# Second norm's row scaling on GpSimd, gate folded into the expert sum, last head's low parts shared evenly, gates rounded one and a half heads earlier

## The chip, the core and the metric

The kernel runs on one core of a Trainium2 chip. The core has TensorE (matmuls and transposes, PE in the profile), VectorE (DVE), ScalarE (ACT), GpSimd (POOL) and SyncE (SP), which here issues every DMA. Each engine takes its own instructions in the order of the program and waits on semaphores for the others. The metric is the device time of one execution in microseconds (us).

## The reference

One transformer block on x of 2048 tokens by 128 features, with 16 heads of 64 and 8 experts of 512 hidden units. A modulation vector gives six rows of 128: shifts sa and sb, scales ca and cb, gates ga and gb.

```python
ga = (2 * (ga >= 0) - 1) * jnp.maximum(jnp.abs(ga), 0.25)
gb = (2 * (gb >= 0) - 1) * jnp.maximum(jnp.abs(gb), 0.25)
h = layernorm(x) * (1 + ca) + sa
x = x + ga * attention(h)        # causal, rotary, position slopes, 16 heads, output projection + b_out
h = layernorm(x) * (1 + cb) + sb
weights = sigmoid(h @ Wg + bg);  weights = weights * (weights > 0.5)
expert_out[e] = relu(h @ W1[e] + b1[e]) @ W2[e] + b2[e]
x = x + gb * sum_e weights[:, e] * expert_out[e]
```

Nearly every product is made from high and low parts (high is the value rounded to the matmul's type, low is what the rounding left), so that three matmuls stand for one exact product.

## The kernel before

**Attention.** The 16 heads run one after another in slots (`slot`), each in 18 pairs p of score strips. For pair p TensorE scores (`score`, L1164 and L1167) three pairs ahead, ScalarE takes the exponential twice (`exponentiate`, L866 to f16 `prob_hi` and L867 to f32 `prob`), and the low part `prob_lo` = `prob` - `prob_hi` of each of the 36 strips is made by `weights_low` (L459): 30 strips on GpSimd, 6 on VectorE, as the list `LOW_BY` says. TensorE then weighs the values with both parts (`weigh`, L1194 to L1198). ScalarE may not overwrite a buffer before its low part is done, and is two pairs ahead of TensorE's weighing. In the same slots TensorE computes the scores of the next head a second time for its row maxima (`max_bank`, L1140), VectorE reduces them (L592), and at p = 13 the maxima are turned (`turn_maxima`, L1151), negated (`negate`, L603, into `negm`) and sent by a DMA into a row of `Qx`, for which the next head's first `score` waits (it stands at p = 15). The last two heads have no projection of later heads beside them, the last one no maxima either.

**The last head (the sixteenth)** also prepares the output projection at three pairs, `OUTPUT_AT` = [6, 8, 11]. At 6 TensorE multiplies the value bias by the output weights `wo_f` (L1223), and VectorE rounds both gates (L633 to L639, eight instructions, each waiting for the one before). At 8 VectorE scales `wo_f` by ga (L648), and at 9 ScalarE copies its high part (`wo_hi`, L878). At 11 VectorE takes the low part and adds the projected bias to all of `xt` (L654).

**Projection and second norm.** 32 units n = 0 to 31 (4 blocks of 512 tokens by 8 slices of features) follow: TensorE turns unit n + 2 (`turn_unit`, L1322) and projects unit n (L1337 to L1339), ScalarE rounds the turned unit (L946) and VectorE makes its low part (L730). Among the units stands the second norm of each block b, at n = 8b plus a number: the block is copied (9) and turned back (11), `mean` adds it to `xt` and takes the statistics (13, VectorE), ScalarE takes the root (14, L974), `scale_block` inverts it and scales the four 128-row pieces (14, VectorE, L759), TensorE turns them (`turn_norm`, 15, L1354), ScalarE modulates (16, L981), TensorE routes (18, L1359), ScalarE takes the sigmoid (19, L985), VectorE masks (22). Root and sigmoid need different tables of ScalarE, so each is preceded by a table load. GpSimd splits the expert weights W1 and W2 into high and low parts (`split_weights`, L1073 and L1075, four chunks each), and the modulated blocks (`split_block`). The DMA queue loads W2 over the rows of block 0 once unit 15 is turned.

**Experts.** From n = 32 on each step q = n - 32 is one hidden slice (L1374 to L1376), with the down product of step q - 4 (L1390 to L1392). After every fourth step VectorE multiplies an expert's output by its router weights and adds it to `acc` (`combine`, L793 to L798). After the eighth expert `gate` adds the expert biases (L803) and multiplies by gb (L807); then the block is turned (L1409), added to `xt` (L812) and stored. The router weights are spread over all partitions by a DMA of 2 MB per block, into `stage` (where W2 was) and `cs` (where W1 was) in turn.

## Time and profile before

| | |
|---|---|
| three runs | 1077.55, 1077.78, 1079.39 us |
| the profiled execution | 1076.77 us, its span 1075.0 us |
| busy | TensorE 94%, VectorE 85%, ScalarE 74%, GpSimd 68% |
| granted TensorE clock, mean | 0.977 |
| first projection of a unit | at 821.39 us |
| start of the expert steps | about 875 us |

The profile is of one execution; the span is its part between the first and the last instruction. Rows of a timeline give start, duration, engine, line, what is written and read, and in brackets the idle time before the instruction and what ended it; xN means that N such instructions are taken together. Several instructions in one row can overlap in the engine's pipeline, so a row's duration is that of all N.

### The profile page before, as it was taken

Reading aid. Unit: us, or ns where it says so; the run is one execution under the profiler, and the core shown is the slowest. Engines: PE = TensorE matmul, PEld = TensorE weight load, DVE = VectorE, ACT = ScalarE, POOL = GpSimd, SP = SyncE. Lnnn points to the kernel's source line nnn. Section 1 sums busy time; section 2 is a strip of 40 time slices with the busy share of each in tenths; the row PEclk is TensorE's granted clock in tenths of the full one; section 3 lists DMA queues with packets and bytes.
Section 4 is the critical chain, followed back from the end, with each engine's and each line's share of the span. In section 5 each row is a group of like instructions: output and inputs, shape, how many; then the busy total and the mean of one; then the engine's idle time right before and its main releaser. Section 6 shows DMA issues by size and latency. Waiting matters only on the chain.

```text
span 1075.0 us, 26714 instructions
## 1 busy us (share of the span) xinstructions
PE 1009.7 (94%) x10372; PEld 795.9 (74%) x10372; DVE 914.0 (85%) x1554; ACT 793.3 (74%) x994; POOL 735.8 (68%) x616
## 2 busy tenths in 40 slices
PE   4688999999999999999999999999998878999997
PEld 2455787877778777787877878778877646878775
DVE  7876899999999999999999999997754667888887
ACT  3474878778777787777778787788885657888885
POOL 3366889989899898998989899898899250000000
PEclk9896999999999999999999999999999989999999
DMA  8387253625536254352634536255433233032100
GB/s 216 132 272 165 57 137 55 138 64 101 122 57 148 46 122 108 57 144 49 136 84 81 142 50 137 68 95 131 130 121 121 113 76 83 13 76 62 27 11 10
DMA packets 141072, 106.37 MB, mean 99 GB/s; under 512 B 112361, under 2 KB 116978, under 8 KB 140178
## 3 DMA queue, kind: packets, MB, share of 16 engines
q1 hardware_dynamic: 140946, 104.67, 41.7%
q8 instruction: 82, 1.34, 0.5%
q14 instruction: 44, 0.36, 0.1%
HBM read 36.28 MB, written 17.89 MB: 50 GB/s over the span
## 4 chain that ended last, share of the span: by engine, by line
PE 48%; POOL 26%; issue 15%; DVE 6%; ACT 3%; SPq 1%; POOLq 0%; DMA 0%; ACTq 0%; DVEq 0%
POOL prob_lo L459 22%; PE psB L1140 7%; PE psA L1164 5%; PE psA L1167 5%; POOL qk L1002 3%; PE psB L1194 3%; PE psB L1196 3%; PE psA L1374 3%; PE psB L1198 3%; PE psA L1375 3%; PE psA L1376 3%; PE psB L1391 3%; PE psB L1392 3%; PE psB L1390 3%; SPq L1487 1%
## 5 line engine op out<-in xcount | busy, mean ns | idle before, releaser
L459 POOL TENSOR_TENSOR prob_lo<-prob,prob_hi 128x512 f16<-128x512 f32 x480 | 561.2, 1194 | 56.2 <-ACT prob L867 53.7
L866 ACT ACTIVATE prob_hi<-psA 128x1024 f16<-128x1024 f32 (+1 forms) x288 | 282.1, 979 | 151.6 <-PE psA L1167 81.0
L592 DVE TENSOR_REDUCE mxp<-psB 128x1 f32<-128x512 f32 (+3 forms) x640 | 347.9, 601 | 22.7 <-PE psB L1145 11.3
L867 ACT ACTIVATE prob<-psA 128x1024 f32<-128x1024 f32 (+1 forms) x288 | 281.1, 976 | 0.0
L1194 PE MATMUL psB<-v,prob_hi 128*128 128x65 f16 x2176 | 236.1, 194 | 8.1 <-POOL prob_lo L459 7.8
L1194 PEld LDWEIGHTS psB<-v,prob_hi 128*128 128x128 f16 x2176 | 201.0, 96 | 57.7 <-issue 27.7
L1164 PE MATMUL psA<-Qx,Kx 69*128 69x512 f32 (+3 forms) x640 | 240.4, 380 | 3.1 <-ACT prob L867 3.1
L1196 PE MATMUL psB<-v,prob_hi 128*128 128x64 f16 x2176 | 235.0, 196 | 0.0
L1198 PE MATMUL psB<-v,prob_lo 128*128 128x65 f16 x2176 | 233.3, 192 | 0.0
L1167 PE MATMUL psA<-Ql,Kl 128*128 128x512 f32 (+3 forms) x640 | 229.7, 369 | 0.0
L1140 PE MATMUL psB<-Kx,Qx 68*128 68x512 f32 (+3 forms) x640 | 207.5, 414 | 5.0 <-DVE mxp L592 3.5
L1198 PEld LDWEIGHTS psB<-v,prob_lo 128*128 128x128 f16 x2176 | 203.8, 99 | 0.0
L1196 PEld LDWEIGHTS psB<-v,prob_hi 128*128 128x128 f16 x2176 | 203.2, 97 | 0.0
L1164 PEld LDWEIGHTS psA<-Qx,Kx 69*128 69x128 f32 x640 | 122.2, 191 | 19.1 <-ACT prob L867 3.3
L1167 PEld LDWEIGHTS psA<-Ql,Kl 128*128 128x128 f32 x640 | 122.9, 192 | 18.1
L1140 PEld LDWEIGHTS psB<-Kx,Qx 68*128 68x128 f32 x640 | 105.2, 193 | 32.5 <-DVE mxp L592 30.7
L1002 POOL TENSOR_TENSOR qk<-qk,rope_sin 128x512 f32<-128x512 f32 x56 | 92.3, 1649 | 28.3 <-DVE rope_sin L571 26.8
L459 DVE TENSOR_TENSOR prob_lo<-prob,prob_hi 128x512 f16<-128x512 f32 x96 | 94.9, 1000 | 18.9 <-ACT prob L867 16.5
L959 ACT ACTIVATE qk_parts<-psA,b_sb 128x512 fp32r<-128x512 f32 x128 | 88.0, 689 | 24.3 <-PE psB L1392 24.3
L781 DVE TENSOR_TENSOR qk_parts<-prob,qk_parts 128x512 fp32r<-128x512 f32 x128 | 86.7, 699 | 19.0 <-ACT qk_parts L959 16.0
L571 DVE SCALAR_TENSOR_TENSOR rope_sin<-psB,bqk_sb,cs 64x512 f32<-64x512 f32 x112 | 84.0, 750 | 3.6
L953 ACT ACTIVATE prob<-psA,b_sb 128x512 f32<-128x512 f32 x96 | 66.2, 690 | 19.1 <-PE psA L1376 19.1
(186 smaller groups left out, 1451.0 us busy)
## 6 DMA issues: line engine op xcount, KB each, us to landing
Kl<-qk_parts SPq DMA_DIRECT2D x128, 128.0 KB, 3.0
Ql<-qk_parts SPq DMA_DIRECT2D x64, 192.0 KB, 3.3
Kx<-qk_parts SPq DMA_DIRECT2D x64, 128.0 KB
v<-v_scratch SPq DMA_DIRECT2D x32, 256.0 KB, 6.0
att_scratch<-att SPq DMA_DIRECT2D x14, 512.0 KB, 4.2
Qx<-qk_parts SPq DMA_DIRECT2D x32, 192.0 KB
v_scratch<-prob_hi SPq DMA_DIRECT2D x16, 256.0 KB, 2.5
v_scratch<-prob_lo SPq DMA_DIRECT2D x16, 256.0 KB, 2.8
```

The costliest lines, as they stand in the source:

```text
L459: engine.tensor_tensor(strip(prob_lo, h, j), prob[:, j % (2 * NP), c0:c1], strip(prob_hi, h, j), ALU.subtract).then_inc(s_pl[LOW_BY[j]], 1)
L592: red = dve.tensor_reduce(mxp[:, qt, k0 // TB:k0 // TB + 1], ring(k)[:, col:col + w], AX.X, ALU.max)
L866: act.activation(prob_hi[:, 2 * n:2 * n + 2, :].rearrange("p a b -> p (a b)")[:, c0:c1], scores, ACT.Exp)
L867: act.activation(prob[:, 2 * (p % NP):2 * (p % NP) + 2, :].rearrange("p a b -> p (a b)")[:, c0:c1], scores, ACT.Exp).then_inc(s_exp, 1)
L959: act.activation(hidden(qk_hi, q), unit_bank(q), ACT.Relu, bias=b1_sb[:, q % NQ:q % NQ + 1]).then_inc(s_hh, 1)
L1002: pool.tensor_tensor(qk[:, t], qk[:, t], rope_sin[:, b % 2, :], ALU.add).then_inc(s_qk, 1)
L1140: mm = pe.matmul(ring(k)[:, col:col + w], Qx[0:KA, g.par, qt * P:(qt + 1) * P], Kx[0:KA, g.par, k0:k0 + w], start=first, stop=True, skip_g ...
L1164: pe.matmul(o, Kx[0:KM, h.par, k], Qx[0:KM, h.par, q0:q0 + w], start=first, stop=False, skip_group_check=True)
L1167: mm = pe.matmul(o, Kl[:, h.par, k], Ql[:, h.par, q0:q0 + w], start=False, stop=True, skip_group_check=True)
L1194: pe.matmul(o, hi, v[:, 0:VW], start=(kt == 0 and t == 0), stop=False, skip_group_check=True)
L1196: pe.matmul(o[:, 0:DH], hi, v[:, VW:VW + DH], start=False, stop=False, skip_group_check=True)
L1198: mm = pe.matmul(o, lo, v[:, 0:VW], start=False, stop=(kt == TPB * b + min(t, 2)), skip_group_check=True)
```

## The change

Four edits. (1) The last head's 36 low parts are shared 18 to 18 between VectorE and GpSimd, and its preparation of the output weights is spread over the pairs 2, 4, 9, 11 and 13, with `xt` done in two halves. The gates are rounded in the fourteenth head, after pair 12's work and ahead of the negation. (2) The four scalings of each norm block move from VectorE to GpSimd (`scale`), among the chunks of W2's split, two of which now stand ahead of the second block's scaling. The places of the norm's later steps move back by one to four units. (3) `gate` is gone: gb is a scalar operand of each multiplication in `combine`, the expert biases are added after the sixth expert, and the eighth addition writes what is turned. (4) `cs` takes the first block's router weights and `stage` the second's, and the DMA queue waits for W1's split alone before the first.

```diff
-XC = 2 * E + 1
+XC = 2 * E
+
+BIAS_BEHIND = E - 3
...
-LOW_BY = [int(j % 2 == 0 or j // 2 not in LOW_PAIRS) for j in range(NS)]
...
+GATES_AT = 12
+OUTPUT_AT = [2, 4, 9, 11, 13]
+HALF = NT // 2
...
-MEAN_AT, ROOT_AT, SCALE_AT, SPREAD_AT = 13, 14, 14, 15
-MODULATE_AT, ROUTE_AT, GATE_AT, MASK_AT = 16, 18, 19, 22
+MEAN_AT, ROOT_AT, SCALE_AT, SPREAD_AT = 13, 15, 15, 18
...
+LOW_BY = [[int(j % 2 == 0 or j // 2 not in LOW_PAIRS) for j in range(NS)], [(j + 1) % 2 for j in range(NS)]]
...
-        spread = [stage, cs[:].rearrange("p a b -> p (a b)")]
+        spread = [cs[:].rearrange("p a b -> p (a b)"), stage]
...
-                                 ALU.subtract).then_inc(s_pl[LOW_BY[j]], 1)
+                                 ALU.subtract).then_inc(s_pl[low_by(h, j)], 1)
...
+            def gates():
+
+                dve.wait_ge(s_wl, H)
...
+                        ins.then_inc(s_ga, 1)
+
             def output_weights(step):
-                if step == 0:
-
-                    dve.wait_ge(s_ld_wo, 16)
...
-                elif step == 1:
+                if step == 1:
                     dve.wait_ge(s_bvo, 1)
...
-                else:
+                elif step == 2:
                     dve.wait_ge(s_woh, 1)
                     dve.tensor_tensor(wo_lo, wo_f, wo_hi, ALU.subtract).then_inc(s_wo, 1)
+                elif step > 2:
+                    half = slice((step - 3) * HALF, (step - 2) * HALF)
                     dve.wait_ge(s_bias, 1)
-                    dve.tensor_tensor(xt[:], xt[:], ring(1)[:, 0:D].unsqueeze(1).to_broadcast([P, NT, D]),
+                    dve.tensor_tensor(xt[:, half, :], xt[:, half, :],
+                                      ring(1)[:, 0:D].unsqueeze(1).to_broadcast([P, HALF, D]),
                                       ALU.add).then_inc(s_x2, 1)
...
+                    if placing and not projecting and p == GATES_AT:
+                        gates()
                     if not maximum and p in OUTPUT_AT:
                         output_weights(OUTPUT_AT.index(p))
...
             def scale_block(b):
-                done = 1 + XS * b + 1 + 2 * TPB
                 dve.wait_ge(s_sq, b + 1)
                 dve.reciprocal(rstd[:, TPB * b:TPB * (b + 1)],
                                rstd[:, TPB * b:TPB * (b + 1)]).then_inc(s_x2, 1)
-                dve.wait_ge(s_x2, done + 1)
...
-                for t in range(TPB):
-                    k = TPB * b + t
-                    dve.tensor_scalar(xn2[b % 2][:, t * P:(t + 1) * P], xt[:, k, :], mv[:, k, 0:1],
-                                      rstd[:, k:k + 1], ALU.subtract, ALU.mult).then_inc(s_x2, 1)
...
+                gate = modc[:, 5:6]
                 dve.wait_ge(s_dn, HC * (g + 1))
                 o, weights = psV[:, g % 2, :], spread[tb % 2][:, e * TB:(e + 1) * TB]
                 if e == 0:
                     dve.wait_ge(s_wb[tb % 2], 16 * (tb // 2 + 1))
                     if tb:
-                        dve.wait_ge(s_c, done)
-                    dve.tensor_tensor(acc, o, weights, ALU.mult).then_inc(s_c, 1)
+                        dve.wait_ge(s_c, XC * tb)
+                    dve.scalar_tensor_tensor(acc, o, gate, weights, ALU.mult, ALU.mult).then_inc(s_c, 1)
                 else:
-                    dve.wait_ge(s_c, done + 2 * e - 1)
...
-            def gate(tb):
-                dve.wait_ge(s_o, tb + 1)
-                dve.wait_ge(s_c, XC * tb + XC - 2)
-                dve.tensor_tensor(acc, acc, psJ[:, 0, :], ALU.add).then_inc(s_c, 1)
-                dve.wait_ge(s_c, XC * tb + XC - 1)
-                if tb:
-                    dve.wait_ge(s_yt, tb)
-                dve.tensor_scalar(gacc, acc, modc[:, 5:6], None, ALU.mult).then_inc(s_c, 1)
+                    dve.wait_ge(s_c, multiplied(g) - 1)
+                    dve.scalar_tensor_tensor(ctmp, o, gate, weights, ALU.mult, ALU.mult).then_inc(s_c, 1)
+                    dve.wait_ge(s_c, multiplied(g))
+                    if e == E - 1 and tb:
+                        dve.wait_ge(s_yt, tb)
+                    dve.tensor_tensor(gacc if e == E - 1 else acc, acc, ctmp, ALU.add).then_inc(s_c, 1)
+                if e == BIAS_BEHIND:
+                    dve.wait_ge(s_o, tb + 1)
+                    dve.wait_ge(s_c, multiplied(g) + 1)
+                    dve.scalar_tensor_tensor(acc, psJ[:, 0, :], gate, acc, ALU.mult, ALU.add).then_inc(s_c, 1)
...
-                    if not maximum and p == OUTPUT_AT[1] + 1:
+                    if not maximum and p == OUTPUT_AT[1] + 3:
                         act.wait_ge(s_wo, 1)
...
+            def split_weights(n, parts):
...
+                for k in parts:
                     c = slice(k * E * HID // FW, (k + 1) * E * HID // FW)
                     pool.tensor_copy(high[:, c], full[:, c]).then_inc(s_fwh, 1)
                     pool.wait_ge(s_fwh, FW * n + k + 1)
                     pool.tensor_tensor(low[:, c], full[:, c], high[:, c], ALU.subtract).then_inc(s_fw, 1)
 
+            def scale(b):
+                pool.wait_ge(s_x2, X0 + XS * (b + 1))
+                if b >= 2:
+                    pool.wait_ge(s_xT, b - 1)
+                elif b == 0:
+
+                    pool.wait_ge(s_atT, 2 * CH)
+                for t in range(TPB):
+                    k = TPB * b + t
+                    pool.tensor_scalar(xn2[b % 2][:, t * P:(t + 1) * P], xt[:, k, :], mv[:, k, 0:1],
+                                       rstd[:, k:k + 1], ALU.subtract, ALU.mult).then_inc(s_xs, 1)
...
-            split_weights(0)
+            split_weights(0, range(FW))
+            scale(0)
             split_block(0)
+            split_weights(1, range(0, 2))
+            scale(1)
             split_block(1)
-            split_weights(1)
+            split_weights(1, range(2, 3))
+            scale(2)
+            split_weights(1, range(3, FW))
             split_block(2)
+            scale(3)
             split_block(3)
...
-                pe.wait_ge(s_x2, 1 + XS * (b + 1))
+                pe.wait_ge(s_xs, TPB * (b + 1))
...
                 pe.wait_ge(s_r, tb + 1)
                 if tb:
-                    pe.wait_ge(s_c, XC * tb - 1)
+                    pe.wait_ge(s_c, multiplied(E * (tb - 1) + BIAS_BEHIND) + 2)
                 else:
-                    pe.wait_ge(s_x2, 1 + XS * (NB - 1) + 1)
+                    pe.wait_ge(s_x2, X0 + XS * (NB - 1) + 1)
...
-            sp.wait_ge(s_fw, 2 * FW)
             for b in range(NB):
                 sp.wait_ge(s_r, b + 1)
                 sp.dma_start(wt_dram[:, b * TB:(b + 1) * TB], router[b]).then_inc(s_wt_st, 16)
                 sp.wait_ge(s_wt_st, 16 * (b + 1))
                 if b < 2:
+
+                    sp.wait_ge(s_fw, (b + 1) * FW)
                     spread_weights(b)
```

VectorE in the fourteenth head, from its last maxima (`mx`) to the second normalisation of the next head. Before:

```order
L597 TENSOR_REDUCE mx<-mxp 128x16
L582 TENSOR_TENSOR qk_parts<-qk,qk_parts 128x512
L603 TENSOR_SCALAR negm<-psB 16x128
L459 TENSOR_TENSOR prob_lo<-prob,prob_hi 128x512 x2
L459 TENSOR_TENSOR prob_lo<-prob,prob_hi 128x256
L459 TENSOR_TENSOR prob_lo<-prob,prob_hi 128x512
```

And after the change:

```order
L618 TENSOR_REDUCE mx<-mxp 128x16
L603 TENSOR_TENSOR qk_parts<-qk,qk_parts 128x512
L653 TENSOR_SCALAR wf<-ga 128x128
L655 TENSOR_SCALAR wf<-wf 128x128
L657 TENSOR_TENSOR wf<-ga,wf 128x128
L659 SCALAR_TENSOR_TENSOR ga<-wf 128x128
L653 TENSOR_SCALAR ccol<-modc 128x1
L655 TENSOR_SCALAR ccol<-ccol 128x1
L657 TENSOR_TENSOR ccol<-modc,ccol 128x1
L659 SCALAR_TENSOR_TENSOR modc<-ccol 128x1
L624 TENSOR_SCALAR negm<-psB 16x128
L480 TENSOR_TENSOR prob_lo<-prob,prob_hi 128x512 x2
```

The eight gate instructions now stand between the last projected low part and the negation.

GpSimd after the W1 split (`v` is the buffer of the scaled and modulated blocks, `Kl` and `Ql` take W2). Before:

```order
L1083 CAST hTh<-v 128x512
L1085 TENSOR_TENSOR hTl<-v,hTh 128x512
L1083 CAST hTh<-v 128x512
L1085 TENSOR_TENSOR hTl<-v,hTh 128x512
L1073 CAST Kl<-qk_parts 128x1024
L1075 TENSOR_TENSOR Ql<-qk_parts,Kl 128x1024
L1073 CAST Kl<-qk_parts 128x1024
L1075 TENSOR_TENSOR Ql<-qk_parts,Kl 128x1024
```

And after the change:

```order
L1097 TENSOR_SCALAR v<-xt,mv,rstd 128x128 x4
L1106 CAST hTh<-v 128x512
L1108 TENSOR_TENSOR hTl<-v,hTh 128x512
L1084 CAST Kl<-qk_parts 128x1024
L1086 TENSOR_TENSOR Ql<-qk_parts,Kl 128x1024
L1084 CAST Kl<-qk_parts 128x1024
L1086 TENSOR_TENSOR Ql<-qk_parts,Kl 128x1024
L1097 TENSOR_SCALAR v<-xt,mv,rstd 128x128 x4
L1106 CAST hTh<-v 128x512
L1108 TENSOR_TENSOR hTl<-v,hTh 128x512
```

Two chunks of W2, which wait for its load, now stand ahead of the second block's scaling.

ScalarE in the last units of the projection, third block's root and second block's sigmoid (`prob<-psB,bg_sb`). Before:

```order
L985 ACT_TABLE_LOAD
L985 ACTIVATE prob<-psB,bg_sb 8x512
L946 CAST qk_parts<-psA 128x512 x3
L974 ACT_TABLE_LOAD
L974 ACTIVATE rstd<-mv,eps 128x4
L946 CAST qk_parts<-psA 128x512
```

And after the change:

```order
L957 CAST qk_parts<-psA 128x512 x3
L985 ACT_TABLE_LOAD
L985 ACTIVATE rstd<-mv,eps 128x4
L996 ACT_TABLE_LOAD
L996 ACTIVATE prob<-psB,bg_sb 8x512
L964 ACTIVATE prob<-psA,b_sb 128x512
```

Root and sigmoid, three units apart before, now stand at one place.

## Rows read from the trace of the kernel before

**Rows 1.** Windows: length, busy us of PE, PEld, DVE, ACT, POOL, clock, DMA
```profile
736.00:782.00 46.00, 46.00 (x645) 37.91 (x645) 32.22 (x59) 37.47 (x43) 39.13 (x34) 1.00 0.51 137
782.00:819.00 37.00, 33.29 (x512) 27.16 (x509) 18.28 (x26) 29.22 (x33) 36.05 (x31) 0.96 0.25 89
819.00:864.00 45.00, 41.25 (x242) 32.16 (x241) 27.98 (x65) 27.38 (x45) 21.64 (x15) 0.99 0.38 139
864.00:896.00 32.00, 19.80 (x72) 14.23 (x71) 20.89 (x42) 16.31 (x27) 9.63 (x8) 0.79 0.50 105
896.00:1067.00 171.00, 170.69 (x741) 136.71 (x740) 142.10 (x216) 140.74 (x210) 1.90 (x2) 1.00 0.16 35
```

**Rows 2.** Waits, 819 to 896 us: total us, times, longest
```profile
PE psB L1337 <- DVE qk_parts L730: 11.4, 8, 6.7
PE psB L1354 <- DVE v L759: 4.3, 1, 4.3
```

**Rows 3.** Timeline of the last head: ScalarE, and TensorE after it
```profile
800.41 1.05 ACT L878 CAST hTh<-rope_sin 128x1024 fp32r<-128x1024 f32 x1 [1.20 <-DVE rope_sin L648]
814.03 0.83 ACT L867 ACTIVATE prob<-psA 128x768 f32<-128x768 f32 x1
818.84 0.46 PE L1322 MATMUL psA<-eye,qk_parts 128*128 128x128 f32 x1
```

**Rows 4.** Low-part subtraction of the strips on VectorE, ns min/median/max
```profile
L459 DVE TENSOR_TENSOR prob_lo<-prob,prob_hi x96: 576/819/1582, 104.9 to 814.9; 128x512 f16<-128x512 f32 x80, 128x256 f16<-128x256 f32 x16
```

**Rows 5.** VectorE, first and last of the eight gate instructions
```profile
791.42 0.22 DVE L633 TENSOR_SCALAR wf<-ga 128x128 f32<-128x128 f32 x1
796.16 1.09 DVE L639 SCALAR_TENSOR_TENSOR modc<-ccol 128x1 f32<-128x1 f32 x1
```

**Rows 6.** Fourteenth head: negation, GpSimd, first score; landing of negm
```profile
732.71 0.27 DVE L603 TENSOR_SCALAR negm<-psB 16x128 fp32r<-16x128 f32 x1
733.66 5.16 POOL L459 TENSOR_TENSOR prob_lo<-prob,prob_hi 128x512 f16<-128x512 f32 x4 [1.42 <-ACT prob L867]
735.86 0.48 PE L1164 MATMUL psA<-Qx,Kx 69*128 69x512 f32 x1
DMA to landing us min/median/max: 1.8/1.8/2.5
```

**Rows 7.** Scaling on VectorE; first and last of the W2 split on GpSimd
```profile
L759 DVE TENSOR_SCALAR v<-xt,mv,rstd x16: 340/346/2501, 838.1 to 890.7; 128x128 f32<-128x128 f32 x16
865.58 6.38 DVE L759 TENSOR_SCALAR v<-xt,mv,rstd 128x128 f32<-128x128 f32 x4
858.13 1.05 POOL L1073 CAST Kl<-qk_parts 128x1024 fp32r<-128x1024 f32 x1
869.53 2.34 POOL L1075 TENSOR_TENSOR Ql<-qk_parts,Kl 128x1024 fp32r<-128x1024 f32 x1
```

**Rows 8.** Granted clock of TensorE in two stretches
```profile
872.00:878.00 6.00, 4.80 (x14) 3.88 (x15) 1.15 (x2) 0.98 (x2) 0.00 (x0) 0.52 0.44 102
891.00:895.00 4.00, 3.87 (x12) 3.20 (x13) 2.02 (x4) 1.12 (x2) 0.00 (x0) 0.57 0.77 156
```

**Rows 9.** GpSimd, 128x128 with two inputs, ns min/median/max
```profile
L996 POOL TENSOR_TENSOR wl<-wf,wh x16: 447/452/465, 16.5 to 670.8; 128x128 fp32r<-128x128 f32 x16
```

**Rows 10.** Load of W2: issue, and KB and us to landing
```profile
837.66 0.43 SPq L1584 DMA_DIRECT2D qk_parts<-in_w  x1
qk_parts<-in_w SPq DMA_DIRECT2D x1, 2048.0 KB, 8.8
```

**Rows 11.** VectorE at the end; a scalar_tensor_tensor with a PSUM input
```profile
1069.58 0.69 DVE L803 TENSOR_TENSOR rope_sin<-rope_sin,psB 128x512 f32<-128x512 f32 x1
1070.30 0.49 DVE L807 TENSOR_SCALAR att<-rope_sin,modc 128x512 f32<-128x512 f32 x1
L568 DVE SCALAR_TENSOR_TENSOR qk<-psB,bqk_sb,cs x56: 742/750/752, 27.3 to 697.4; 128x512 f32<-128x512 f32 x56
```

**Rows 12.** ScalarE: the first table load of the second norm
```profile
836.29 1.28 ACT L974 ACT_TABLE_LOAD   x1
```

77 lines of the change are left out of this document (35 added, 42 removed).

## The prediction

> **What bounds the kernel now.** I read the windows by stage first: a stage in which TensorE is busy throughout has only TensorE to blame. From 736 to 782 us (the fifteenth head) it is busy 46.00 of 46.00 us, in the expert steps from 896 to 1067 us 170.69 of 171.00 [rows 1]. In those two stretches a saving on VectorE, ScalarE or GpSimd is worth nothing, and a delay put on TensorE is lost for good. Three stretches are different. In the last head TensorE works 33.29 of 37.00 us while GpSimd works 36.05. In the projection with the second norm it works 41.25 of 45.00 and then 19.80 of 32.00, with a mean granted clock of 0.79 in the latter [rows 1]. So 3.75 + 12.20 = 15.95 us of idle time lie between 819 and 896. The list of waits says for what: 11.4 us for VectorE's low parts of the turned units (8 waits, the longest 6.7), and 4.3 us for VectorE's scaled rows ahead of a turn [rows 2]. The long one has its cause in the same place. VectorE's four scalings of block 2 begin at 865.58 and last 6.38 us, where the shortest single one takes 340 ns and the median 346 [rows 7]; they end at 871.96, just when GpSimd ends its split of W2 (858.13 to 869.53 + 2.34 = 871.87). VectorE was kept waiting by GpSimd, and every low part stood behind. Two stretches at about half clock (0.5, that is 1.2 GHz) follow the long idle times [rows 8].
>
> **Edit 2, the norm.** All four scalings leave VectorE, so the 6.38 us cannot recur there. GpSimd's price for one is not in the trace. Its nearest row is a 128x128 with two inputs, 452 ns [rows 9], and a scaling reads one tensor, so this bounds it loosely from above; from below, VectorE's own 340 ns [rows 7]. I take 0.45, 1.8 us a block. The Trainium skill, GPSIMD Engine Reference, Key points, speaks against the move: for elementwise work VectorE is about twice as fast. By that rule a block would cost 4 x 2 x 0.34 = 2.7 us, and the sum below would be 0.9 us worse, from the one place where the queue is tight.
>
> That place is the second block. I count in the times of before. W2 is issued at 837.66 and lands 8.8 us later, at 846.5 [rows 10]; GpSimd ends the first block's split at about 846.7. Two chunks are half of 858.13 to 871.87, 6.9 us, so the second scaling starts at 853.6 and ends at 855.4. Its turn stands at unit 26. TensorE needs about 1.2 us a unit with the extras (41.25 us for the first 30 or so units of [rows 1]) and gets there at about 855.1 if it is not held up: 0.3 us of waiting. The third scaling (from 862, after one more chunk) ends at 863.8, and its turn stands two steps into the experts, at 865; the fourth has three microseconds to spare. The first needs no cover: the turn is three units later than it was.
>
> ScalarE changes too. Root and sigmoid of neighbouring blocks stand at one place (units 23 and 31, step 7). The worst has two table loads of 1.28 us [rows 12] with 0.3 for the root and 0.7 for the sigmoid behind them, 3.5 us in which no turned unit is rounded. TensorE has two units in hand there (2.3 us), and a wait of ScalarE for the turn and the route falls away as these stand two steps earlier than their readers, not one. I keep 0.6 us at unit 24, nothing at 31, where the last units are already rounded, and nothing at step 7, where four steps are in hand. Without that cover it would cost the 3.5. The statistics stay together on VectorE (about 1.95 us): 0.2 us as now at block 0, 0.9 at block 2, and 0.4 at the last turning back. New and remaining waits together: 0.3 + 0.6 + 0.2 + 0.9 + 0.4 = 2.4, beside 0.6 for filling the pipe at the start, which stays. So 15.95 - 3.0 = 12.95 us of idle time go. The half clock behind it goes too: 4.80 us of work at 0.52 and 3.87 at 0.57 [rows 8] cost 2.30 + 1.66 = 4.0. Sum of the edit: **17.0 us**. Its bounds are 19.3 (no new wait) and 9 (rival 1).
>
> Edit 4 only has to keep up: the first spread of router weights used to follow all of W2's split. Now mask (unit 24, about 852) and spread leave room of some ten microseconds before the first `combine`. I cost it at nothing; W1's split is its cover.
>
> **Edit 1, the last head.** ScalarE's last exponential ends at 814.03 + 0.83 = 814.86, yet TensorE leaves the head at 818.84 [rows 3], 3.98 later, because GpSimd is behind. With 18 strips it has 36.05 x 18 / 30 = 21.6 us of work. The end is then the last strip on GpSimd (5.16 / 4 = 1.29 us [rows 6]) and TensorE's last two strips, 0.6: 2.0 in place of 4.0. The wait of 1.20 us for the scaled weights [rows 3] goes as well, since they are ready three pairs ahead. The first turn, now at half clock (0.46 us for one [rows 3]), gains 0.5. Together **3.7 us**; bounds 2.0 (only the tail) and 5.2 (all 3.71 us of idle and the 4% of clock [rows 1]). VectorE goes from 18.28 us of 37 to 18.28 - 5.8 (gates) + 12 x 0.82 [rows 4] = 22.3; the strips' delay is covered by TensorE's score of the next pair. If they all took the longest row, 1.58, it would be 18.28 - 5.8 + 12 x 1.58 + 6 x 0.76 = 36, and the cover is gone (rival 3).
>
> **Edit 1, the gates.** They run from 791.42 to 797.25 now, 5.8 us, most of it waiting beside a busy GpSimd: the last, on 128x1, takes 1.09, the first, on 128x128, 0.22 [rows 5]. In the fourteenth head they go ahead of the negation at 732.71, and behind the negation stand a DMA that lands 1.8 us after its issue (2.5 at most) and the next head's first score, which TensorE reaches at 735.86 [rows 6]. 732.98 + 1.8 = 734.8 leaves 1.1 us. GpSimd is idle for 1.42 us until 733.66 and then busy to 738.82 [rows 6], so the first three or four run freely and the others go by its instructions: I take 3.4 us in all, between 1.8 (eight of 0.22) and 5.8. TensorE then waits 3.4 - 1.1 = 2.3, with the semaphores **2.5 us**, and nothing behind absorbs it, as the fifteenth head has no idle time. Bounds: 0.7, and 4.9 with up to 2 more if the clock falls.
>
> **Edit 3.** During the expert steps VectorE is not the bound: 0.06 us more per multiplication (750 ns for a scalar_tensor_tensor from PSUM [rows 11] against 0.69) costs nothing. At the very end the bias addition (1069.58) and the gate (1070.30 + 0.49) stand between the last expert and the last turn, 1.21 us [rows 11]; both go, less 0.06: **1.15 us**.
>
> **Sum.** 17.0 + 3.7 + 1.15 - 2.5 = 19.35. The profiled execution took 1076.8 us: 1057.4. The median of the runs is 1.0 above it (1077.78), so 1058.4 as these are taken. About 0.2% is what a measurement of this kernel can tell from no change.
>
> **Rivals.** (1) GpSimd's queue becomes the late one in the norm. For: W2's chunks stand ahead of two scalings. If a scaling costs 1.05 us (the 128x1024 copy's time [rows 7]), 4.2 a block, the second turn is 2.4 us late and the third 3.5, and each lets the clock fall as in [rows 8], 2 more once: 8 worse, 1066.5. Against: 452 ns for more reading. Chance 0.17.
> (2) The gates cost little (GpSimd's idle time holds them) and the waits I kept are absorbed: 19.3 for the norm, 0.7 for the gates, 4.5 for the head, 1.15: 1053.5. Chance 0.15.
> (3) VectorE and GpSimd hinder each other in the last head, as the two strips of a pair are now made at the same time. Edit 1 gives nothing there, and with the gates' 2.5 the sum is 15.6: 1062.1. The Trainium skill, GPSIMD Engine Reference, Key points, has it so: the two share their SBUF interfaces, and VectorE's instructions with two SBUF inputs contend. The trace agrees in that such strips spread from 576 to 1582 ns [rows 4]. Chance 0.1.
> (4) Slower than before: a scaling of two scalars by row is slow on GpSimd as such. It decides from about 3.2 us each: GpSimd's stream from 846.7 to the third scaling is then 12.3 + 8 x 3.2 = 38 us against the 18.5 that TensorE leaves, 19.5 late, which eats the sum; at 3.5 it is 1081. Against: its longest row of any kind here, on 128x1024, is 2.4. Chance 0.03.
>
> **Chances.** The forecast (1055.5 to 1061.5) 0.55, the rivals as given. The range takes in the forecast, rivals 2 and 3 and most of rival 1: 1052.5 to 1066.5. Faster 0.96, same 0.01, slower 0.03.
>
> **What the new profile would show.** Four scalings on GpSimd of about 0.45 us each, none of VectorE's beside them; TensorE's idle time between the last head and step 16 down from 16 to about 3 us, with no half clock after the first units; TensorE leaving the last head about 2 us behind ScalarE; a new gap of 2 to 3 us before the first score of the fifteenth head, with the gates ahead; VectorE's last addition followed at once by the turn. I am wrong if scalings cost over 0.8, if ScalarE's double table load stops TensorE at unit 24 or 31 for over 1 us, or if the gap at the gates is over 5.

## The result and the profile after

The changed kernel takes **1066.5 us** (median of 4 runs, 1065.9 to 1067.7) against 1078.4 for the kernel before on the same chip (4 runs, 1077.6 to 1079.4): ratio 0.9891, 95% interval 0.9874 to 0.9908. On a second chip it took 1067.2, ratio 0.9897 (0.9882 to 0.9912). It is faster, by 11.9 us and not by 19.4; the time lies at the very edge of the stated range, which ended at 1066.5. Its profiled execution took 1066.3 us, span 1064.5.

The windows by stage, shifted to the same stages as [rows 1] (columns as there):

```profile
736.00:785.00 49.00, 47.13 (x621) 39.12 (x620) 32.88 (x61) 35.46 (x40) 38.50 (x33) 0.93 0.49 129
785.00:822.00 37.00, 35.17 (x565) 28.70 (x562) 23.84 (x33) 32.25 (x37) 28.35 (x20) 1.00 0.24 89
822.00:864.00 42.00, 39.09 (x239) 31.27 (x237) 27.67 (x58) 24.21 (x42) 30.25 (x25) 1.00 0.51 168
864.00:890.00 26.00, 20.93 (x88) 14.03 (x87) 18.18 (x35) 21.13 (x32) 16.00 (x14) 1.00 0.79 135
890.00:1056.00 166.00, 166.00 (x722) 133.14 (x721) 139.44 (x209) 137.72 (x206) 1.91 (x2) 1.00 0.15 31
```

The fifteenth head, where TensorE had no idle time at all, now has 1.87 us of it and a granted clock of 0.93. The last head's idle time fell from 3.71 to 1.83 us, and its clock is whole. From 822 to 890 TensorE is idle for 2.91 + 5.07 = 7.98 us, against 15.95 before, and no clock below 1.00 is left there; the forecast had 3.0.

To say where each microsecond went I cut both executions at five instructions that both have, and added up the stretches between their start times. A is the reduction to `mx` that ends the fifteenth head's maxima (731.70 before), B the negation for the last head (773.48), C the first `project_unit`, D the first `output_biases`, and then the end of the span.

| us | to A | A to B: gates | B to C: last head | C to D: projection, norm | D to end | span |
|---|---|---|---|---|---|---|
| before | 731.7 | 41.8 | 47.9 | 85.4 | 168.2 | 1075.0 |
| changed | 732.7 | 47.0 | 44.1 | 73.7 | 167.0 | 1064.5 |
| difference | +1.0 | **+5.2** | **-3.8** | **-11.7** | **-1.2** | -10.5 |
| forecast | 0 | +2.5 | -3.7 | -17.0 | -1.15 | -19.35 |

The stretch to A has no changed instruction; in the fourteen profiled executions of this study it spreads from 731.7 to 733.8 us. That is the noise that a single execution carries, and the stretches are read beside it.

**Gates.** VectorE around the negation, then TensorE's next score (columns: start, us, engine, line, operation, tiles, count, in brackets the idle time ahead):

```profile
733.66 0.21 DVE L653 TENSOR_SCALAR wf<-ga 128x128 f32<-128x128 f32 x1
735.85 1.09 DVE L659 SCALAR_TENSOR_TENSOR modc<-ccol 128x1 f32<-128x1 f32 x1
736.86 0.27 DVE L624 TENSOR_SCALAR negm<-psB 16x128 fp32r<-16x128 f32 x1
```
```profile
739.03 0.77 PE L1193 MATMUL psA<-Qx,Kx 69*128 69x512 f32 x1 [0.70 <-issue]
```

The gates take 733.66 to 736.86 = 3.2 us (3.4 forecast). The score comes 6.37 us behind the reduction to `mx`, against 4.16 before [rows 6]: 2.2 us of waiting, as forecast. What was not in the sum stands behind it:

```profile
739.00:745.00 6.00, 5.97 (x53) 5.29 (x54) 1.11 (x2) 2.90 (x4) 3.17 (x3) 0.50 0.65 145
745.00:747.00 2.00, 2.00 (x30) 1.65 (x28) 0.00 (x0) 1.14 (x3) 1.20 (x3) 0.82 0.66 170
```

Six microseconds at 1.2 GHz (0.50) in a stage in which TensorE is the bound: 6 x 0.5 = 3.0 us lost.

**Last head.** ScalarE's last exponential now ends at 819.46, and TensorE's first turn starts 2.24 us behind it (before: 3.98, [rows 3]).

```profile
818.55 0.91 ACT L878 ACTIVATE prob<-psA 128x768 f32<-128x768 f32 x1
```
```profile
L480 DVE TENSOR_TENSOR prob_lo<-prob,prob_hi x108: 424/785/1659, 105.9 to 819.5; 128x512 f16<-128x512 f32 x91, 128x256 f16<-128x256 f32 x17
```

**Norm.** The scalings' group, with who waits for it; then block 3 on VectorE and GpSimd, and TensorE's turn:

```profile
L1097 POOL TENSOR_SCALAR v<-xt,mv,rstd x16: 792/800/1722, 841.8 to 885.8; 128x128 f32<-128x128 f32 x16
...
  PEld psB L1383: 5.1, 3
  PE psB L1383: 3.7, 2
```
```profile
883.15 0.17 DVE L775 RECIPROCAL rstd<-rstd 128x4 f32<-128x4 f32 x1
```
```profile
883.43 4.06 POOL L1097 TENSOR_SCALAR v<-xt,mv,rstd 128x128 f32<-128x128 f32 x4 [5.84 <-DVE rstd L775]
```
```profile
887.54 0.66 PE L1383 MATMUL psB<-eye,v 128*128 128x128 f32 x4 [3.41 <-POOL v L1097]
```

One scaling costs 0.80 us, not 0.45, and a block takes 3.1 to 4.1. Block 3's is waited for almost in full: TensorE is ready at 884.1 and turns at 887.54. The second gap ends at 857.67 (1.41 us). It is a wait for a low part that stood behind VectorE's mask, an operation on 8x512 that takes 0.67 alone and took 2.31 us here beside GpSimd, and 2.88 the second time:

```profile
857.67 0.50 PE L1366 MATMUL psB<-qk_parts,hTh 128*128 128x512 f32 x1 [1.41 <-DVE qk_parts L757]
854.71 2.31 DVE L780 SCALAR_TENSOR_TENSOR prob<-prob 8x512 f32<-8x512 f32 x1
871.64 2.88 DVE L780 SCALAR_TENSOR_TENSOR prob<-prob 8x512 f32<-8x512 f32 x1
```

The two gaps, 1.41 and 3.41 us, are 4.8 of the 5.3 that the norm lacks; the other 3.2 us of idle time between 822 and 890 are about the 3.0 that the forecast had kept. **Tail.** The bias and the gate are gone from VectorE's end; the sum's last part is followed by the turn and the addition, where [rows 11] has two more operations.

```profile
1059.62 0.69 DVE L816 TENSOR_TENSOR att<-rope_sin 128x512 f32<-128x512 f32 x1
1061.06 0.69 DVE L825 TENSOR_TENSOR xt<-psB,xt 128x512 f32<-128x512 f32 x1 [0.75 <-PE psB L1438]
```

### The profile page after: what moved, and what is told of

The parts are those of the page before. It is cut to its first block, busy times and chain, and to the rows that moved or that the text cites. A ratio compares the mean times of both kernels' runs of the same rounds, so it can differ in the third digit from the quotient of the medians.

```text
span 1064.5 us, 26710 instructions
## 1 busy us (share of the span) xinstructions
PE 1007.2 (95%) x10372; PEld 793.5 (75%) x10372; DVE 915.8 (86%) x1547; ACT 791.6 (74%) x992; POOL 741.6 (70%) x620
## 4 chain that ended last, share of the span: by engine, by line
PE 47%; POOL 27%; issue 15%; DVE 7%; ACT 2%; DMA 1%; POOLq 0%; SPq 0%; DVEq 0%; ACTq 0%
POOL prob_lo L480 22%; PE psB L1169 8%; PE psA L1193 5%; PE psA L1196 5%; POOL qk L1013 3%; PE psB L1223 3%; PE psB L1225 3%; PE psA L1403 3%; PE psB L1227 3%; PE psB L1419 3%; PE psB L1421 2%; PE psA L1405 2%; PE psA L1404 2%; PE psB L1420 2%; DVE mxp L613 2%
## 5 line engine op out<-in xcount | busy, mean ns | idle before, releaser
L480 POOL TENSOR_TENSOR prob_lo<-prob,prob_hi 128x512 f16<-128x512 f32 x468 | 552.5, 1205 | 67.4 <-ACT prob L878 63.6
L480 DVE TENSOR_TENSOR prob_lo<-prob,prob_hi 128x512 f16<-128x512 f32 (+1 forms) x108 | 104.5, 981 | 21.2 <-ACT prob L878 18.8
L603 DVE TENSOR_TENSOR qk_parts<-qk,qk_parts 128x512 fp32r<-128x512 f32 x60 | 73.0, 1217 | 0.0
```

Source lines behind the costliest of these rows:

```text
L480: engine.tensor_tensor(strip(prob_lo, h, j), prob[:, j % (2 * NP), c0:c1], strip(prob_hi, h, j), ALU.subtract).then_inc(s_pl[low_by(h, j)], 1)
```

## The experiments

Stretches of each experiment are cut as above. After the result my theory was: the gates cost 5.2 us because they stand ahead of the negation, and the norm lacks 5.3 because GpSimd's scaling is slow and late. The rival was more uncomfortable: that moving the scaling to another engine never was what gave the 11.7. Eleven variants follow, and the changed kernel once more; the table has the same stretches. Medians are over 4 to 10 runs, each against the kernel before on the same chip.

| kernel | A to B | B to C | C to D | D to end | span | median | ratio to before (95%) |
|---|---|---|---|---|---|---|---|
| changed, second chip | 45.6 | 44.1 | 75.1 | 167.5 | 1064.7 | 1067.2 | 0.9897 (0.9882-0.9912) |
| gates_behind | 41.9 | 44.1 | 75.0 | 167.4 | 1061.9 | 1063.9 | 0.9863 (0.9849-0.9878) |
| before_gates_ahead | 45.6 | 47.5 | 85.4 | 168.6 | 1080.7 | 1082.5 | 1.0040 (1.0027-1.0053) |
| before_even | 41.8 | 46.4 | 86.3 | 168.6 | 1074.7 | 1076.8 | 0.9991 (0.9981-1.0001) |
| block3_vector | 47.0 | 44.1 | 71.5 | 167.0 | 1062.7 | 1064.2 | 0.9866 (0.9850-0.9883) |
| all_vector | 45.6 | 44.1 | 71.5 | 167.4 | 1062.3 | 1064.5 | 0.9876 (0.9862-0.9891) |
| vector_w2_whole | 45.5 | 44.1 | 71.3 | 167.0 | 1061.4 | 1063.2 | 0.9867 (0.9852-0.9882) |
| vector_w2_early | 45.5 | 44.1 | 69.0 | 167.0 | 1057.4 | 1060.0 | 0.9832 (0.9818-0.9847) |
| before_pieces | 41.8 | 47.9 | 81.3 | 168.7 | 1073.4 | 1076.0 | 0.9979 (0.9964-0.9994) |
| old_places | 47.0 | 44.1 | 87.1 | 167.4 | 1079.0 | 1077.2 | 0.9996 (0.9985-1.0007) |
| both_mended | 41.9 | 44.1 | 69.0 | 167.0 | 1055.6 | 1057.3 | 0.9808 (0.9793-0.9823) |
| pool_forms | 45.6 | 44.1 | 70.2 | 167.0 | 1060.0 | 1061.7 | one run |

> The changed kernel once more, beside the next three on one chip: 1066.5 us again by every theory, with sections as in its first profile (from the last turning unit's first projection to the first bias product of the experts 73.7 us).

It came out so, apart from A to B (1.4 shorter) and C to D (1.3 longer): that much one execution of the same code may differ in a stretch.

### The gates and the last head

**gates_behind.**

```
-GATES_AT = 12
+GATES_AT = 13
```

> The changed kernel with its eight gate instructions one step later in the fourteenth head (step 13 in place of 12), behind the negation of the maxima and behind that step's low parts. My theory: the gates cost 5.2 us in the changed kernel (2.2 us of waiting of TensorE for the first score of the fifteenth head, 3.0 us at half clock behind it), all because they stand ahead of the negation; behind it the whole 5.2 goes, time 1061.3 us, the first score follows the negation by 3.1 us as before, and no half clock stands behind it. Rival A: only the direct wait goes, the half clock has another cause: 1064.3. Rival B: the gates, now beside a busy GpSimd (5.8 us in the kernel before), make the low parts of the fifteenth head late by as much: no gain, 1066 or more.

VectorE's negation, a strip and the first gates, then the fifteenth head's window:

```profile
734.47 0.27 DVE L624 TENSOR_SCALAR negm<-psB 16x128 fp32r<-16x128 f32 x1
734.67 0.67 DVE L480 TENSOR_TENSOR prob_lo<-prob,prob_hi 128x512 f16<-128x512 f32 x1
735.27 0.21 DVE L653 TENSOR_SCALAR wf<-ga 128x128 f32<-128x128 f32 x1
735.52 1.15 DVE L655 TENSOR_SCALAR wf<-wf 128x128 f32<-128x128 f32 x1
```
```profile
736.00:782.00 46.00, 46.00 (x646) 38.18 (x646) 35.03 (x65) 37.43 (x42) 38.72 (x34) 1.00 0.52 137
```

The same eight instructions one step later cost TensorE nothing: A to B is 41.9 us again, and the window from 736 to 782 reads as in [rows 1], 46.00 of 46.00 at a whole clock. Yet they take longer there (735.27 to 740.26 = 5.0 us against 3.2). The mechanisms of rival A and rival B fall by the trace. The median does not part the theories as well: 1063.9 lies nearer to rival A's 1064.3 than to the theory's 1061.3. In the median the gain is 3.7 us by the two ratios (0.9897 - 0.9863, on different chips), less than the 5.1 of the first profile; the changed kernel's second profile has 3.8 to win, and the median lies near that. The norm's stretch is 75.0 here, as in the second profile.

**before_gates_ahead.** The `gates()` of the change, in the kernel before; step 0 of the last head is empty.

```
+                    if placing and not projecting and p == GATES_AT:
+                        gates()
```

> The kernel before with the eight gate instructions alone moved from the last head (step 6) to the fourteenth head (step 12), ahead of the negation; nothing else changed. My theory: 5.2 us slower for the wait and the half clock behind it, less at most 0.5 that the last head gains with 5.8 us less on VectorE: 1083.4 us. The prediction's price: 2.5, so 1080.9. Rival: the cost seen in the changed kernel is chance or belongs to other edits: 1078.4.

4.3 us slower (interval 2.9 to 5.7), by the median 1082.5 against 1083.4 expected: A to B costs 3.8, and the last head gives back 0.4. The prediction's 2.5 net is under the interval.

**before_even.** The kernel before with the even sharing alone.

```
-LOW_BY = [int(j % 2 == 0 or j // 2 not in LOW_PAIRS) for j in range(NS)]
+LOW_BY = [[int(j % 2 == 0 or j // 2 not in LOW_PAIRS) for j in range(NS)], [(j + 1) % 2 for j in range(NS)]]
```

> The kernel before with one part of the change alone: the low parts of the last head shared evenly between VectorE and GpSimd. The gates stay in the last head at step 6 and the three weight steps at 6, 8 and 11, as before. By difference between other kernels the sharing is worth 3.4 us (fifteenth and last head 3.8 us shorter with it and the gates gone, 0.4 shorter with the gates gone alone). Theory: it brings at least 3 us even with the gates beside it, 1075.3 us, since TensorE's score of the next pair covers VectorE; then the gates need not have been moved at all, and moving them lost 3.8 to 5.2 us for 0.4. Rival: the 5.8 us of gates among twice as many strips on VectorE hold TensorE up, and of the 3.4 no more than 1 is left, 1077.7: then moving them was necessary, and only its place was wrong.

My theory here was wrong, and the rival was right in its number only. B to C gains 1.5 us, not 3.4, and the time about 1.0 by the ratio (interval -0.1 to 2.0, which takes in no change). VectorE's scaling of the output weights, ScalarE's copy of them, TensorE's next score and the windows show how:

```profile
799.58 1.26 DVE L660 SCALAR_TENSOR_TENSOR rope_sin<-rope_sin,vscale,ga 128x1024 f32<-128x1024 f32 x1
800.87 1.05 ACT L890 CAST hTh<-rope_sin 128x1024 fp32r<-128x1024 f32 x1 [1.71 <-DVE rope_sin L660]
803.81 0.50 PE L1176 MATMUL psA<-Qx,Kx 69*128 69x512 f32 x1 [1.42 <-ACT prob L879]
```
```profile
790.00:798.00 8.00, 8.00 (x126) 6.57 (x125) 6.31 (x14) 6.34 (x8) 4.58 (x5) 1.00 0.25 102
799.00:806.00 7.00, 5.23 (x78) 4.07 (x78) 4.13 (x7) 5.29 (x7) 4.99 (x4) 1.00 0.01 2
806.00:810.00 4.00, 4.00 (x32) 2.97 (x31) 4.00 (x3) 3.35 (x4) 3.74 (x3) 0.57 0.01 2
```

The gates themselves (792.97 to 796.68) hold nothing up: TensorE is busy throughout around them. It is the weight steps. ScalarE waits 1.71 us for the scaled weights, its exponentials stand behind that copy, and TensorE waits for an exponential. It idles 1.77 us of seven and then works four at 0.57, another 1.7. So of the 3.8 us in the last head about 1.5 are the sharing, and with the gates gone alone (before_gates_ahead) 0.4. The rest, about 1.9, came with the weight steps spread over more pairs, where ScalarE's copy waits for nothing; that is a difference between kernels, no run has the spread alone. That the gates had to be moved at all is not shown.

### The norm: engine, places, or pieces

**block3_vector** and **all_vector.** The scaling is a function of its engine and called from `scale_block` where the tuple says so: `(0, 0, 0, 1)` and `(1, 1, 1, 1)`.

```
+                if SCALED_BY_VECTOR[b]:
+                    scale(dve, b)
```

> The changed kernel with the scaling of block 3 alone back on VectorE (behind its reciprocal), blocks 0 to 2 on GpSimd. TensorE idled 3.4 us ahead of the last turn, while GpSimd took 4.06 us for four scalings and VectorE had nothing else. My theory: the price of GpSimd's scaling is what made this wait; on VectorE with GpSimd idle it is 4 x 0.34 = 1.4 us, so the wait falls to 0.7 to 1.0 us and the time by 2.5, to 1064.0 us. Rival: the wait is set by the chain of table load, root and reciprocal ahead of the scaling and the low parts of the hidden units slip instead: 1066.

> The changed kernel with all sixteen scalings on VectorE, at the places and in the order of the changed kernel (W2's split still in three pieces on GpSimd). It tells what the engine is worth apart from the places. Theory: the places and the split of W2 gave most of the norm's 11.7 us; VectorE's scalings beside GpSimd's split of W2 take up to 6 us as in the kernel before for one or two blocks, but block 3 is 2.5 us cheaper: 1066 to 1069. Rival (the prediction's reasoning): the move of the engine is what gave the gain, and without it the low parts wait again for 6 us and the half clock returns: 1072 or more. Third: GpSimd's price of 0.8 to 1.0 us was a loss throughout and VectorE at these places is better: 1062.

VectorE's four scaling groups with all on it, then block 3's turn with block 3 alone on it:

```profile
841.29 1.12 DVE L492 TENSOR_SCALAR v<-xt,mv,rstd 128x128 f32<-128x128 f32 x4
851.95 4.83 DVE L492 TENSOR_SCALAR v<-xt,mv,rstd 128x128 f32<-128x128 f32 x4
866.76 4.50 DVE L492 TENSOR_SCALAR v<-xt,mv,rstd 128x128 f32<-128x128 f32 x4
882.50 1.11 DVE L492 TENSOR_SCALAR v<-xt,mv,rstd 128x128 f32<-128x128 f32 x4
```
```profile
885.15 0.63 PE L1389 MATMUL psB<-eye,v 128*128 128x128 f32 x4 [0.45 <-DVE v L492]
```

TensorE behind the scaling of block 1, with all on VectorE:

```profile
857.43 0.50 PE L1372 MATMUL psB<-qk_parts,hTh 128*128 128x512 f32 x1 [2.50 <-DVE qk_parts L769]
```

Block 3 on VectorE takes 1.1 us in place of 4.1, and TensorE's gap falls from 3.41 to 0.45; C to D gives 2.2 us. With all sixteen on VectorE C to D is the same 71.5, although two blocks take 4.8 and 4.5 us beside GpSimd's split. So the move to GpSimd, the heart of the predicted gain, is a loss in the stretch at these places: 2.2 us against the changed kernel's first profile, 3.5 against its second and gates_behind (by the ratios of the whole time 1.6 to 2.3, with intervals that overlap). All of it is block 3; for the other three the engine made no difference. The 1064.5 lies between what the first and the third theory had; the rival's 1072 is out. VectorE's 4.8 us at block 1 do return as idle time: the low parts behind it keep TensorE waiting for 2.50 us, where the changed kernel has 1.41 behind the mask. The 4.5 us at block 2 cost 0.7, a wait of the turn.

**vector_w2_whole.** As all_vector, and W2's split in one piece behind block 1, as before the change.

```
             split_block(0)
-            split_weights(1, range(0, 2))
             split_block(1)
-            split_weights(1, range(2, 3))
-            split_weights(1, range(3, FW))
+            split_weights(1, range(FW))
             split_block(2)
```

> All sixteen scalings on VectorE at the places of the changed kernel, and GpSimd's split of W2 in one piece behind the split of block 1, as in the kernel before. What is left of the change in the norm is then only the places (turn three steps later, root, route and mask later) and the order of the two spreads. The stretch from the first projection to the first bias product took 85.4 us before, 73.7 with the change, 71.5 with VectorE scaling and W2 in pieces. Theory A: the places give nearly all of it, since a late scaling now has three units of cover: about 73, time 1066. Theory B: the pieces give it, and with W2 whole GpSimd meets the scaling of block 2 as before (over 6 us) and the low parts stand behind it: 80 or more, time 1073 or more, with W2's last product possibly late as well.

VectorE's last low parts, block 2's scaling and the next mask, then TensorE's turn:

```profile
862.49 1.25 DVE L769 TENSOR_TENSOR qk_parts<-psA,qk_parts 128x512 fp32r<-128x512 f32 x2
864.25 5.20 DVE L492 TENSOR_SCALAR v<-xt,mv,rstd 128x128 f32<-128x128 f32 x4
869.97 2.88 DVE L794 SCALAR_TENSOR_TENSOR prob<-prob 8x512 f32<-8x512 f32 x1
869.50 0.66 PE L1379 MATMUL psB<-eye,v 128*128 128x128 f32 x4 [1.44 <-DVE v L492]
```

And the same place in the kernel before:

```profile
872.48 0.67 DVE L730 TENSOR_TENSOR qk_parts<-psA,qk_parts 128x512 fp32r<-128x512 f32 x1
873.20 0.79 PE L1337 MATMUL psB<-qk_parts,hTh 128*128 128x512 f32 x1 [6.73 <-DVE qk_parts L730]
```

Theory A holds, and clearly: C to D is 71.3. Here the scaling of block 2 meets the split as in [rows 7] (5.20 us, and a mask of 2.88 behind it), and it costs TensorE 1.44 us in place of 6.73. One step later it stands behind the last low part of a turned unit; before, that low part stood behind it (872.48). Against the kernel before the stretch is 14.1 us shorter, with the engine and the split of W2 as they were. The two kernels still differ in edits 1, 3 and 4, so the 14.1 are the places' only as far as old_places below bears it out.

**before_pieces.** The other half of the table: the kernel before, with half of W2's split ahead of block 1's.

```
             split_block(0)
+            split_weights(1, range(0, 2))
             split_block(1)
-            split_weights(1)
+            split_weights(1, range(2, FW))
```

> The kernel before with one change: GpSimd splits W2 in two pieces, half behind block 0 and half behind block 1, in place of all behind block 1. Scaling on VectorE, at its old places, turn one step behind. Theory A (the places matter): the 6.4 us scaling only moves to another block, since the two engines still meet: 1077 to 1079. Theory B (the pieces matter): the worst scaling falls to 4.8 us as it does with the places of the changed kernel, and the half clock goes: 1072.

VectorE's scalings of blocks 1 and 2, and TensorE's wait for scaled rows:

```profile
853.68 2.93 DVE L759 TENSOR_SCALAR v<-xt,mv,rstd 128x128 f32<-128x128 f32 x4
869.51 1.12 DVE L759 TENSOR_SCALAR v<-xt,mv,rstd 128x128 f32<-128x128 f32 x4
```
```profile
PE psB L1355 <- DVE v L759: 4.3, 1, 4.3
```

Neither number came: 2.3 us faster by the ratio (0.6 to 3.9; single runs from 1072.9 to 1078.7). Block 2's scaling falls from 6.38 us to 1.12, block 1's grows to 2.93, and C to D gains 4.1 in the profile: at the old places the contended scaling did cost something. But the wait of 4.3 for the scaled rows, as in [rows 2], stays to the digit. It is block 3's turn, whose scaling takes 1.1 us in both kernels: one step behind the root it waits for a chain (statistics, table load, root, reciprocal, scaling), not for a contended scaling.

**old_places.** The changed kernel with the steps of before.

```
-MEAN_AT, ROOT_AT, SCALE_AT, SPREAD_AT = 13, 15, 15, 18
-MODULATE_AT, ROUTE_AT, GATE_AT, MASK_AT = 20, 22, 23, 24
+MEAN_AT, ROOT_AT, SCALE_AT, SPREAD_AT = 13, 14, 14, 15
+MODULATE_AT, ROUTE_AT, GATE_AT, MASK_AT = 16, 18, 19, 22
```

> The changed kernel (GpSimd scales, W2 in pieces, gates ahead, last head shared evenly) with one thing undone: mean, root, reciprocal, turn, modulation, route, sigmoid and mask stand at the steps of the kernel before, the turn one step behind the reciprocal. If the prediction's reasoning holds (the engine is what frees the low parts), the stretch from the first projection to the first bias product stays near 74 us and the time near 1067. My theory now: the places did it. GpSimd's four scalings of 3.2 to 4 us then stand uncovered ahead of each turn, one step behind the root, where VectorE's took 1.1: the stretch takes 81 (before with W2 in pieces) + 4 x 2.2 = 90 us less what was idle anyway, 83 to 90, time 1076 to 1083.

The waits from 820 to 905 us (us in total, times, longest), those for GpSimd's scalings:

```profile
PE psB L1383 <- POOL v L1097: 11.0, 4, 7.2
```

Ratio 0.9996: the whole gain is gone, ten microseconds for eight numbers. TensorE waits 11.0 us for GpSimd's scalings. The profiled execution was the slowest of ten (1080.8; they go down to 1075.4), so its 87.1 is some 3.6 us above the median's. If all of that lies in C to D, the median's stretch is 83.5. So at the old places the engine costs 2 to 6 us (against 81.3 for VectorE with W2 in pieces), at the new ones 2.2 to 3.5. The places give 9 to 13 us of the stretch with GpSimd scaling (11 by the ratios of the whole time; here nothing else differs), 9.8 with VectorE and W2 in pieces (81.3 to 71.5), and 14.1 with W2 whole, the last two between kernels that also differ in edits 1, 3 and 4. The eight numbers were only ever changed together.

**vector_w2_early.** All on VectorE, W2's split as early as its load allows, and kept off block 1's scaling.

```
             split_block(0)
+            split_weights(1, range(0, 1))
+            pool.wait_ge(s_xs, 2 * TPB)
+            split_weights(1, range(1, FW))
             split_block(1)
```

> All scalings on VectorE; GpSimd splits W2's first part behind block 0, then waits until VectorE has scaled block 1, then splits the three other parts, then block 1. With all on VectorE and the changed kernel's order the scalings of blocks 1 and 2 took 4.8 and 4.5 us beside GpSimd's split, those of 0 and 3 1.1 us beside an idle GpSimd. Theory: VectorE's scaling is held up by GpSimd's instructions, so with them apart all four take 1.1 to 1.5 us, TensorE's idle time shrinks by 2 to 3 us in the stretch, and the time is 1062 us. Rival: the scalings' length was covered already, and only their 1.1 us show: 1064.5. Second rival: W2's later parts are late for the first down products: 1065 or more.

VectorE's scalings of blocks 1 and 2 with the mask between:

```profile
850.04 1.93 DVE L492 TENSOR_SCALAR v<-xt,mv,rstd 128x128 f32<-128x128 f32 x4
853.12 0.67 DVE L794 SCALAR_TENSOR_TENSOR prob<-prob 8x512 f32<-8x512 f32 x1
862.58 2.64 DVE L492 TENSOR_SCALAR v<-xt,mv,rstd 128x128 f32<-128x128 f32 x4
```

1060.0, better than the 1062 expected, and 7 us below the changed kernel beside it on one chip, intervals apart. The scalings of blocks 1 and 2 take 1.9 and 2.6, the masks 0.67, and C to D falls to 69.0 (the gap of 2.50 us behind block 1 is 0.24): 16.4 below before, which is nearly the 17.0 that the prediction had promised for GpSimd.

**both_mended.** That kernel with `GATES_AT = 13`.

> The two repairs together: gates one step later, behind the negation (5.1 us less in the fourteenth head, in the profile), and all scalings on VectorE with W2's split early and kept off the scaling of block 1 (4.7 us less in the norm). They lie in stretches that do not touch, so the theory adds them: 1066.9 - 7 = 1060.0 for the second alone as measured, less 3.8 for the first: 1056.2 us. Rival: the first repair's cheaper fourteenth head only shifts the random part of the time (it measured 2.6 less on another chip): 1057.5 to 1058.

1057.3, ratio 0.9808 (0.9793 to 0.9823): it beats both kernels, the one before by 20.7 us and the changed one by 9 to 10. The two repairs add in the stretches (41.9 and 69.0); in the median the second gives 2.6 by the ratios, which is the rival's number. Up to A this execution had 733.5, and 731.8 that of vector_w2_early; so the median's gain below 3.6 may be noise ahead of A, but no run here shows that.

**pool_forms.** Another form of GpSimd's scaling in each block. It leaves out the multiplication in block 1 and the norm in blocks 2 and 3, so only the durations are read from it.

```
+                    if b == 0:
+                        ins = pool.tensor_scalar(o, x, mv[:, k, 0:1], rstd[:, k:k + 1], ALU.subtract, ALU.mult)
+                    elif b == 1:
+                        ins = pool.tensor_scalar(o, x, mv[:, k, 0:1], None, ALU.subtract)
+                    elif b == 2:
+                        ins = pool.tensor_scalar(o, x, 0.5, 2.0, ALU.subtract, ALU.mult)
+                    else:
+                        ins = pool.tensor_copy(o, x)
```

> The changed kernel with another form of GpSimd's scaling in each block: block 0 as it is (two scalars per row, subtract and multiply), block 1 subtracts the mean alone (one scalar per row), block 2 has two constants in place of the two scalars, block 3 is a plain copy; all 128x128. So the multiplication by the root's reciprocal is left out in block 1 and the norm in blocks 2 and 3. It asks what the 0.80 us of one scaling are made of. Theory A (reading the two scalars costs): 0.80, then about 0.6, then 0.35 to 0.45. Theory B (the two operations cost): 0.80, 0.5, 0.80, 0.35. Theory C (a fixed cost per instruction, whatever its form): 0.8 in all, the two-input subtraction's 0.45 being a matter of its type.

The four groups in the order of the blocks (ns of one, least, median, most; then first and last start):

```profile
L1099 POOL TENSOR_SCALAR v<-xt,mv,rstd x4: 787/791/796, 840.7 to 843.1; 128x128 f32<-128x128 f32 x4
```
```profile
L1101 POOL TENSOR_SCALAR v<-xt,mv x4: 595/599/1042, 855.5 to 857.7; 128x128 f32<-128x128 f32 x4
```
```profile
L1103 POOL TENSOR_SCALAR v<-xt x4: 643/644/649, 865.5 to 867.4; 128x128 f32<-128x128 f32 x4
```
```profile
L1105 POOL COPY v<-xt x4: 290/293/294, 881.4 to 882.1; 128x128 f32<-128x128 f32 x4
```

None of the three theories holds in full. Two scalars and two operations 0.79, one of each 0.60, two operations with constants 0.64, a copy 0.29. Going from the copy to any arithmetic of this form costs 0.3, the second operation and scalar together 0.19, and scalars in place of constants 0.15, all in one execution.

**Not tried.** ScalarE's double table load at one step (blocks 2 and 3: 864.51 to 868.1 and 880.86 to 884.4) was not taken apart; how much of the gaps that end at 865.30 (0.73 us) and 875.17 (0.66) is its doing stays open. Nor was the 1.4 us found by which A to B differs between executions of the same code (47.0 and 45.6) traced to more than the longer time at half clock.

## Why the prediction was wrong, step by step

**Which stage is worth what** was right: nothing was gained in the fifteenth head or the expert steps, and a delay there was lost for good.

**The gates (+2.5) failed in size.** Their length (3.4; measured 3.2), the cover (1.1) and the wait (2.3; measured 2.2) held. The clock did not: the sum had nothing for it. The prediction kept "up to 2 more if the clock falls" as a bound, and the clock fell in each of the nine profiled executions with the gates ahead of the negation, for 1.6 us in most and 3.0 in three. In a stage with TensorE busy throughout, the wait's price is the wait and the half clock behind it: 3.8 to 5.2. This is 1.3 to 2.7 us of the miss.

**The norm (-17.0) failed in two terms and in its reason.** The term "4 x 0.45" was mis-sized: 0.80 each, 3.1 to 4.1 a block. The sentence "the fourth has three microseconds to spare" was wrong: the reciprocal ends at 883.3 and TensorE is ready at 884.1, so less than one was spare, and 4.06 us of scaling left a gap of 3.41 (0.45 with block 3 on VectorE). The prediction had asked of each scaling when its queue would reach it, and of this one only that; the chain from the last turning back through table load, root and reciprocal was what set it. The second term is contention: the 6.38 us of VectorE was "removed" with the scalings, but GpSimd still splits W2 at that time, and the next VectorE instruction of that kind, the mask, took the place (2.31 and 2.88 in place of 0.67, and a gap of 1.41). The two are 4.8 of the 5.3 us. The second block's wait came as forecast (0.30), but by two errors that cancelled: its scaling took 3.57 us and not 1.8, and TensorE reached the turn 36.3 us behind the first projection and not 33.7 (41.25 us for 30 units are 1.4 a unit, not 1.2).

The reason failed more deeply. The long scaling and the 6.7 us wait behind it in [rows 2, 7] were read as the loss to be removed, and the engine as the means. With the same contended scaling, 5.20 us on VectorE, and the new places the stretch is shorter than in the changed kernel (71.3 against 73.7 and 75.1). What cost TensorE its time was where the steps stood: block 2's scaling ahead of a low part that TensorE needed (6.73 us), and block 3's turn one step behind the root (4.3 us). The prediction treated the eight new numbers as cover for the move of the engine; they were the gain, and the move a cost of 2.2 to 3.5 us. The Trainium skill, GPSIMD Engine Reference, Key points (for elementwise work VectorE is structurally about twice as fast) was set aside by the 452 ns row of a two-input subtraction. The measured 0.80 against 0.34 is a factor of 2.35, and the estimate from that rule (2.7 a block) was nearer to 3.1 than mine.

**The last head (-3.7) was right** at 3.8, and in its terms as far as the traces show them. The tail behind ScalarE's last exponential shrank by 1.7 us (3.98 to 2.24; forecast 2.0), and before_even, with the even sharing alone, has the same tail (815.49 to 817.75). The wait for the scaled weights, the sum's second term, is gone; in before_even it is 1.71 us, and the head gains only 1.5.

**The tail (-1.15) was right**: 0.7 to 1.2 in the changed kernel's two profiles.

**ScalarE's double load** was put at 0.6 for unit 24; gaps of 0.30 and 0.26 us end there (850.96 and 854.85). But ScalarE rounded nothing from 850.2 to 853.5, VectorE waited 2.51 us for it just ahead of the slow mask, and the 1.41 us gap follows: what the load has in that gap is not parted from the mask's share by any run. In vector_w2_early, with a mask of 0.67, the gap is gone. **Rival 1** named the time (1066.5), with a GpSimd that is late. But it had the second and third block late by 2.4 and 3.5 us at 1.05 a scaling; it was the fourth, at 0.80, and the half clock came at the gates. **Rival 3** did not come: VectorE's strips take up to 1659 ns beside GpSimd (row above), and the score of the next pair covered them.

## What to carry to other kernels

When a change moves an operation to another engine and gives its reader more room at once, price the two apart: try the room alone first, it is the cheaper experiment and may be all of the gain. A late producer is found by following its own chain back to what it waits for, not only by its queue. And nothing, however short, goes ahead of an instruction that TensorE waits for in a stage where TensorE is the bound: one step behind it, the same 3 to 5 us of VectorE's time cost nothing.
